# A fused adapter kernel: the order of its opening stage, and of the GpSimd gathers behind it, is changed

## The diff under test

Loads: the constants CC are issued ahead of W2's first part. Opening: the warm-up is four products and a half-size one in place of seven; VectorE does G3 ahead of W2 and loads its first table rows into registers later; ScalarE casts W2's first part in two pieces. ScalarE casts the parts of V ahead of those of F. VectorE adds the identity to the table W1 once (W1I), so that GpSimd copies BD1's blocks where it added. GpSimd issues four W0 gathers in place of eight before the first diagonals, the other four behind its V splits, and the first eight V gathers ahead of the second diagonals, which now wait for those V rows to have landed.

```diff
...
 NU = 2
-WARM = 7
+WARM = 4
 QB = 4
...
         BD1 = sb("BD1", [128, 2 * QB, 128])
+        W1I = sb("W1I", [128, 8, 64])
         MS = sb("MS", [128, NM, 2, 128], F32R)
...
             sem(f"dve_{n}") for n in ("wpl", "ptl", "v3a", "bpl", "bpm", "v3l", "a2l", "t", "cl"))
-        dve_fl, dve_btl = (sem(f"dve_{n}") for n in ("fl", "btl"))
+        dve_fl, dve_btl, dve_w1i = (sem(f"dve_{n}") for n in ("fl", "btl", "w1i"))
         dve_xl, dve_tap, dve_ml, dve_du, dve_uu, dve_ul, dve_yl, dve_out = (
...
 
+            sp.dma_start(CC[:, :], cc).then_inc(dma_cc, 16)
             load_w2(0)
-            sp.dma_start(CC[:, :], cc).then_inc(dma_cc, 16)
             load_w2(1)
...
             for n in range(WARM):
-                last = pe.matmul(V2B[:, 0:256], UU[:, 0, :], z, start=True, stop=True)
-            last.then_inc(pe_warm, 1)
+                pe.matmul(V2B[:, 0:256], UU[:, 0, :], z, start=True, stop=True)
+            pe.matmul(V2B[:, 0:128], UU[:, 0, :], z[:, 0:128], start=True, stop=True).then_inc(pe_warm, 1)
 
...
             def f_high(k):
-                pe.wait_ge(act_w2h, k + 1)
                 if k == 0:
...
                     pe.wait_ge(act_g3h, k)
-                for c in range(KC):
+                    pe.wait_ge(act_w2h, k + 2)
+                for c in (1, 2, 3, 0):
+                    if k == 0 and c < 2:
+                        pe.wait_ge(act_w2h, 2 - c)
                     f_terms(k, 0, 0, c)
...
             act.dma_start(G3[:, 0, :], wbt[:, 0, :]).then_inc(dma_wbt[0], 16)
-            w2h(0)
+            act.wait_ge(dma_w2[0], 16)
+            copy(W2S[:, 0, 0, 128:512], W2[:, 0, 128:512]).then_inc(act_w2h, 1)
+            act.wait_ge(dve_g2, 1)
+            copy(W2S[:, 0, 0, 0:128], W2[:, 0, 0:128]).then_inc(act_w2h, 1)
             w2h(1)
...
             ch(1)
+            ch(2)
             act.wait_ge(pe_base, 1)
             copy(BC[:, :], BASEB[:, :]).then_inc(act_bc, 1)
-            fh(0)
-            ch(2)
-            fh(1)
-            fh(2)
             ch(3)
-            fh(3)
+            for c in range(KC):
+                fh(c)
             act.wait_ge(pe_bt, 1)
...
             def w2l(k):
-                dve.wait_ge(act_w2h, k + 1)
+                dve.wait_ge(act_w2h, k + 2)
                 minus(W2S[:, k, 1, :], W2[:, k, :], W2S[:, k, 0, :]).then_inc(dve_w2l, 1)
...
             dve.memset(UU[:, :, :], 0.0).then_inc(dve_zero, 1)
-            dve.wait_ge(dma_ir, 16)
-            load_rows(0)
             dve.wait_ge(dma_cc, 16)
-            g2(0)
             g3(0)
...
             dve.tensor_copy(G3S[:, 0, 0, :], G3[:, 0, :]).then_inc(dve_g3h, 1)
+            g2(0)
             g3l(0)
...
             g3l(2)
+            dve.wait_ge(dma_ir, 16)
+            load_rows(0)
             dve.wait_ge(act_pt, 2)
...
             xl(0)
+            dve.wait_ge(dma_w1, 32)
+            dve.tensor_tensor(W1I[:, :, :], W1R[:, :, :],
+                              CC[:, I2:I2 + 64].rearrange("p (o n) -> p o n", o=1).broadcast_to([128, 8, 64]),
+                              ALU.add).then_inc(dve_w1i, 1)
             t(0)
...
                     pool.wait_ge(pe_m, QB * (q - 1))
-                for g in range(q, 2 if q < 2 else min(q + 2, NQ)):
+                for g in range(q, q + 1 if q < 2 else min(q + 2, NQ)):
                     pool.wait_ge(dma_w0[g % 2], 16 * QB * (g // 2 + 1))
-                if q > 1:
-                    for i in range(QB * (q - 1), QB * q):
+                if q:
+                    for i in range(0 if q == 1 else QB * (q - 1), QB * max(q, 2)):
                         pool.wait_ge(dma_v[i % NV], 16 * (i // NV + 1))
...
                         h = slice(64 * b, 64 * b + 64)
-                        pool.tensor_tensor(BD1[h, i % (2 * QB), h],
-                                           W1R[h, bass.DynSlice(rows[2 * i + b], 1), :].rearrange("p o n -> p (o n)"),
-                                           CC[h, 64 * b:64 * b + 64], ALU.add)
+                        pool.tensor_copy(BD1[h, i % (2 * QB), h],
+                                         W1I[h, bass.DynSlice(rows[2 * i + b], 1), :].rearrange("p o n -> p (o n)"))
                 r = slice(QB * (q % 2), QB * (q % 2) + QB)
...
             pool.wait_ge(dve_ix, 4)
-            for i in range(2 * QB):
+            for i in range(QB):
                 gather_w0(i)
...
             pool.wait_ge(dma_cc, 16)
-            pool.wait_ge(dma_w1, 32)
+            pool.wait_ge(dve_w1i, 1)
             diagonals(0)
...
                 cl(e)
-            pool.wait_ge(pool_cl, len(CL_POOL))
-            diagonals(1)
-            pool.wait_ge(pool_bd, 2)
+            for i in range(QB, 2 * QB):
+                gather_w0(i)
             pool.wait_ge(dma_vt, 16 * 5)
...
                 gather_v(i)
+            diagonals(1)
+            pool.wait_ge(pool_bd, 2)
             for i in range(2 * QB, 3 * QB):
...
```

## The computation

```python
x = x + einsum('bct,bcd->bdt', x, L0_weights[i0])          # 200 matrices of 64x64
x = x + einsum('bct,bcd->bdt', x, L1_weights[i1])          # 8 matrices of 64x64
x = x + x @ W2.T + (x @ A2[ia].T) @ B2[ia].T * s2[ia]      # 8 adapters
x = x + x @ Wbase.T + (((x @ Wt.T) @ A3[ie].T) @ B3[ie].T) @ Wp.T * s3[ie]   # 4 adapters
```

## The kernel as it stood

| | before |
|---|---|
| median of three runs | 188.81 us |
| profiled execution, its own time | 188.07 us |
| its span in the trace | 186.3 us |
| TensorE busy | 179.0 us, 96% |
| VectorE busy | 130.8 us, 70% |
| ScalarE busy | 121.0 us, 65% |
| GpSimd busy | 106.1 us, 57% |
| granted TensorE clock | 1.0 in every slice |

### Its profile

The page is one execution under the profiler, slowest core; times in us unless marked ns, Lnnn a source line. Parts: engine busy times, 40 slices in busy tenths (PEclk is TensorE's granted clock), DMA queues, the critical chain, the costliest instruction groups (busy, mean ns, idle before and its releaser), DMA issues.

```text
span 186.3 us, 3344 instructions
## 1 busy us (share of the span) xinstructions
PE 179.0 (96%) x885; PEld 150.1 (81%) x885; DVE 130.8 (70%) x400; ACT 121.0 (65%) x288; POOL 106.1 (57%) x154
## 2 busy tenths in 40 slices
PE   7899999996899999999999999999999999999993
PEld 6689888884688888888888888888888888888882
DVE  0587876994687778757865876587758784875452
ACT  2176947454768767777777777777777777775553
POOL 7017758887787587677848783877287087000000
PEclk9999999999999999999999999999999999999999
DMA  5999632997717347636744763467256705430214
GB/s 149 325 401 374 181 70 113 327 357 220 209 51 247 110 143 204 259 117 206 235 151 127 244 209 130 158 211 243 95 174 209 259 39 176 161 116 2 113 58 169
DMA packets 14626, 34.18 MB, mean 184 GB/s; under 512 B 2048, under 2 KB 2432, under 8 KB 14608
## 3 DMA queue, kind: packets, MB, share of 16 engines
q1 hardware_dynamic: 10816, 24.22, 37.5%
q0 software_dynamic: 3648, 9.49, 17.5%
q10 hardware_dynamic: 144, 0.26, 0.5%
HBM read 23.22 MB, written 10.75 MB: 182 GB/s over the span
## 4 chain that ended last, share of the span: by engine, by line
PE 72%; POOL 8%; DMA 7%; DVE 4%; issue 4%; DVEq 1%; POOLq 1%; ACT 1%; ACTq 0%
PE Y L357 14%; PE Y L359 14%; PE Y L358 14%; PE U L377 7%; PE Y L385 4%; PE Y L386 4%; PE Z L391 4%; PE Z L393 4%; PE Z L392 4%; PE M L369 4%; POOL W0G L797 3%; DMA VP<-v_table,IX 2%; DMA IR<-ireg 2%; POOL BD L822 2%; POOL BD L828 2%
## 5 line engine op out<-in xcount | busy, mean ns | idle before, releaser
L357 PE MATMUL Y<-FH,XS 128*128 128x512 f32 x128 | 50.4, 393 | 0.0
L359 PE MATMUL Y<-FH,XS 128*128 128x512 f32 x128 | 50.0, 390 | 0.0
L358 PE MATMUL Y<-FL,XS 128*128 128x512 f32 x128 | 49.8, 389 | 0.0
L797 POOL DMA_INDIRECT W0G<-w0t,IX x32 | 33.6, 1049 | 18.4 <-DVE IX L701 8.9
L435 ACT ACTIVATE YS<-Y 128x512 fp32r<-128x512 f32 x32 | 19.0, 595 | 27.9 <-PE Y L386 27.6
L804 POOL DMA_INDIRECT VP<-v_table,IX x32 | 31.6, 988 | 9.5 <-issue 7.0
L822 POOL TENSOR_TENSOR BD<-W1R,CC 64x64 f32<-64x64 f32 x64 | 22.4, 350 | 22.1 <-issue 8.7
L583 DVE TENSOR_TENSOR YS<-Y,YS 128x512 fp32r<-128x512 f32 x32 | 21.9, 686 | 12.7 <-ACT YS L435 12.6
L359 PEld LDWEIGHTS Y<-FH,XS 128*128 128x128 f32 x128 | 24.0, 188 | 5.4
L358 PEld LDWEIGHTS Y<-FL,XS 128*128 128x128 f32 x128 | 24.0, 188 | 5.2
L357 PEld LDWEIGHTS Y<-FH,XS 128*128 128x128 f32 x128 | 24.0, 188 | 5.1
(11 more groups left out here) (108 smaller groups left out, 272.1 us busy)
## 6 DMA issues: line engine op xcount, KB each, us to landing
X<-xT SPq DMA_DIRECT2D x16, 512.0 KB, 5.5
out<-OUT SPq DMA_DIRECT2D x14, 512.0 KB, 3.7
v_table<-WPS SPq DMA_DIRECT2D x4, 512.0 KB, 3.1
W<-w SPq DMA_DIRECT2D x4, 256.0 KB, 6.5
WT<-wt SPq DMA_DIRECT2D x4, 256.0 KB, 6.8
OUT<-wpt SPq DMA_DIRECT2D x4, 256.0 KB, 7.1
G<-wbt SPq DMA_DIRECT2D x3, 256.0 KB, 7.4
out<-OUT SPq DMA_DIRECT2D x3, 256.0 KB, 2.1
```

The costliest lines, as they stand in the source:

```text
L357: pe.matmul(yb(i)[:, :], hi, FH[:, k, :], start=(k == 0), stop=False)
L358: pe.matmul(yb(i)[:, :], hi, FL[:, k, :], start=False, stop=False)
L359: last = pe.matmul(yb(i)[:, :], lo, FH[:, k, :], start=False, stop=False)
L797: pool.indirect_dma_start(out=W0G[:, i % (2 * QB), :], out_offset=None, in_=w0t, in_offset=bass.IndirectOffsetOnAxis(ap=IX[:, i:i + 1], ax ...
```

## Measured

Run time went up by 2.3%.

The changed kernel took 193.29 us (median of ten, 192.85 to 195.48), the kernel before 189.05 us beside it; the ratio is 1.0228, with a 95% interval of 1.0181 to 1.0275. The profiled execution took 193.38 us, its span is 191.6 us against 186.3. The kernel before itself spreads between executions, from 188.1 us at a mean granted clock of 1.0 to about 190.9 us at 0.991, and its trace is one of the fastest of them, so the traces differ by 5.3 us where the medians differ by 4.24.

A forecast was written before the change was run, and what follows sets the result against it. The prediction took VectorE's early register loads and TensorE's 1.76 us wait for V rows to bound the opening; GpSimd gains of 0.7, 0.6 and some 0.5 us gave 188.8 - 1.8 = 187.0 us, between 185.6 and 188.6.

The forecast's parts named there:

- the splits' stage: GpSimd from its splits of V to the first V gather: predicted to gain 0.7, 0.6 and some 0.5 us.
- The opening: VectorE's start: register loads taken off it, worth at most 1.45 us, about a third of that expected to survive.
- GpSimd's stage: GpSimd's work up to the V gathers: predicted to let them start about 1.8 us earlier, and lr2(0) with them.
- The three terms: On GpSimd: W0 gathers replacing second diagonals 0.7 us, V part cast earlier 0.6, copies for additions some 0.5.
- the sum: GpSimd's gains up to the V gathers, about 1.8 us, taken off the whole time: 188.8 - 1.8 = 187.0 us.
- unless W1I comes late: Condition on the some 0.5 us that copies in place of additions may save in GpSimd's first diagonals.
- Nearly all of 1.76 us can go: TensorE's stall before lr2(0), waiting for the first V rows: nearly all of its 1.76 us was to vanish.
- The other side: Late GpSimd's ninth V gather, or W1I's place, stalls TensorE: 190.0 us; slower by over 1% had chance 0.09.
- The diagonals' place: Second diagonals behind eight V gathers and their landing make GpSimd some 15 us late; its ninth V gather stalls TensorE.
- W1I's place: On VectorE, W1I before the first part of V could stall TensorE by more than the opening gained: 190.0 us.

## Looking back

### Why the prediction was wrong: the splits' stage was summed, what stood ahead of it and the transfers behind it were not

The main cause of the 2.3% is GpSimd's new order: it leaves 2.45 us of register loads bare behind the wait for the new array W1I, and puts four W0 gathers just ahead of the V gathers. With these two alone undone the kernel took 188.63 us, 4.66 less, which is about where it stood before. With GpSimd's old program put back and the rest of the change kept, the kernel took 186.84 us, a ratio of 0.9831 to the kernel before, where the whole change took 193.29 and a ratio of 1.0228.

- **The opening: right in size, in part by luck.** The prediction said that of the 1.45 us of register loads taken off VectorE's start about a third would survive. With the opening alone changed (GpSimd's old program, no W1I) GpSimd's first split of V started 0.46 us earlier (30.28 against 30.74), and lr2(0) started at 43.57 instead of 44.04, 0.47 us. But behind the first split two things happened that cancel: the V gather was issued 1.11 us earlier (38.80 against 39.91), 0.59 of it the wait for the last part of V, which went as the prediction had it, and it landed 0.64 us more slowly (4.64 against 4.00). In the whole change the first product was 2.2 us earlier (5.74 against 7.93) and the first `main` 0.5 us (32.14 against 32.62): the engines overtake the loads (ScalarE's wait for the Wp loads grew from 1.1 to 2.7 us) and VectorE is full later. In time the gain with the opening alone is 1.7% (ratio 0.9831). A part of this may be the clock: with the shorter stall it stayed at 0.999 or 1.0 in all four executions, while the kernel before ran at 0.991 or lower in most. That its clock falls in this stall is argued from the kernel with only the W0 gathers put back, where it fell behind a stall of 2.58 us; the only trace of the kernel before has it at 1.0. Nor is the clock all of its spread: executions at 0.999 or 1.0 took from 188.1 to 190.5 us, and the cause of that stays open.
- **GpSimd's stage: this step failed.** The prediction summed 0.7, 0.6 and 0.5 us (gathers in the place of the second diagonals, a shorter wait for the last part of V, copies in place of additions) and had the V gathers start 1.8 us earlier; they started 1.05 us later. The three terms together came out as summed, by luck: 0.17, 0.41 and 1.26 us, 1.84. What the sum had at nothing is the start of the first diagonals, which went 2.89 us later (28.54 against 25.65). The words "unless W1I comes late" saw the gate but not what lay behind it: 2.45 us of GpSimd's register loads, which the old order had hidden under the W0 gathers. With only that load moved ahead of the wait the kernel took 190.34 us, 2.95 less.
- **The table's landing was not in the sum.** The prediction took the second diagonals for what held the V gathers back. In the kernel before the table was there 1.8 us before the gather went out, so the sum used up all the room there was. With the register load early and all W0 gathers first, GpSimd was free for 5.58 us before the table had landed, and issued the first V gather at 38.53; with the second diagonals put ahead of it again, at 38.66. So moving the diagonals behind the gathers was worth 0.13 us at the gather there, not 0.7.
- **The transfers were held constant, and did not stay so.** The sum took it that lr2(0) moves as the gather's issue does. The gather's landing went from 4.00 to 6.26 us, with the four W0 gathers just ahead of it and the DMA full; with these put back ahead of the first diagonals, and nothing else, it was 4.2 us and the kernel took 190.81, 2.48 less. The last write of the table went from 4.1 to 5.43 us. With the register load early as well the kernel took 188.63 us: the two shares, 2.95 and 2.48, come to more than the 4.66 of both, since the gather, now earlier, took 5.0 us to land.
- **The stall grew, and carried a second price.** "Nearly all of 1.76 us can go" became 4.77 us. In it the granted clock fell to 0.5, the 1.2 GHz level, at about 45 us, with TensorE idle since 42.6, and came back at about 51.5; lr2(0) to left(0) took 3.98 us against 2.48. Filling the stall with unused products held the clock at 1.0, brought lr2(0) to left(0) down to 2.35 us, and gave back 0.96 us. The prediction had no such term. That fits the Trainium skill, "TensorE: Matmul & The Clock Gate", section "HAM oscillation — how this bites in real kernels", by which a wait for DMA lets the clock fall and the products behind it start cold; the trace agrees, with 0.50 granted in the slice from 48 to 50 us.
- **The other side was named, with the wrong weights.** The prediction gave 190.0 us for the second diagonals behind eight V gathers, or W1I's place. The diagonals' place cost up to 1.48 us: put ahead of the gathers, with the register load early and all W0 gathers first, the kernel took 187.15 us instead of 188.63, of which 0.57 in the traces is a V gather that landed faster. W1I's place cost nothing that shows: with it kept 187.15 us, with GpSimd's old program and no W1I 186.84 us. The other 4.66 of the loss's 6.45 us came back with the register load and the W0 gathers, which the prediction had not counted as costs.

### What to carry to other kernels

When a wait is moved or added on an in-order engine, list everything behind it in program order, register loads too, and ask which of it the old wait had been hiding. When a chain runs through a write to HBM and a gather back, the transfers' times belong to the traffic at that moment: check what is newly issued ahead of them and whether the writes now leave in a bunch. Before an order is changed to free an engine earlier, check that what it then waits for has landed: here GpSimd, once freed, stood idle for 5.58 us in front of an unfinished table. A stall of TensorE that grows by a few microseconds is to be priced with the slow products behind it.

### What the runs showed of the hardware that was not expected

- VectorE's XS subtraction (128x512, both inputs in SBUF) took 1.22 us while GpSimd ran the two 64x256 additions of its second diagonals and 0.73 us at the same place in the kernel that had built them earlier; TensorE waited 0.47 us for VectorE in the one kernel and not in the other. The Trainium skill, "GPSIMD Engine Reference", section "Specifications", says that GpSimd's SBUF interfaces are shared with VectorE and contended by instructions with two SBUF inputs; the trace agrees, 1.22 against 0.73. Beside the 64x64 copies alone two such subtractions of the changed kernel took 1.32 us together and were not slowed; what the copies paid no run here separates.
- GpSimd's copies of 64x64 took 0.237 us in the median where the additions took 0.319 (with the old program): the copy was cheaper, as estimated, yet the kernel with copies and W1I was no faster than the one with additions (187.15 against 186.84 us).
- After the shorter warm-up the first products came 0.43 us apart, until about 7.6 us in the changed kernel, against 0.23 us apart from the first one in the kernel before; the granted clock of that slice is given as 1.0, so no row says why. Products of the same size were 0.43 us apart behind the stall too (47.92 to 48.78), where the granted clock was 0.50.
